# 22 units and 27 gathered blocks instead of 20 and 29, and a landing wait between groups of eight gathers

### Which function is being tuned?

```python
h = jnp.maximum(_layernorm(x), 0.0)                   # (12500, 128)
agg = segment_sum(h[src], dst, num_segments=12500)    # 200000 edges
deg = segment_sum(ones, dst, num_segments=12500)
agg = agg / jnp.maximum(deg, 1.0)[:, None]
t = relu(agg @ Wg + h @ Ws + bg)                      # 128 -> 128
t = tanh(t @ W1 + b1)                                 # 128 -> 512
t = tanh(t @ W2 + b2)                                 # 512 -> 512
return x + (t @ W3 + b3)                              # 512 -> 128
```

### What does the change do?

Two blocks go from the gathered kind to the unit kind: 27 blocks with 54 steps are gathered, 22 blocks are units. The order of periods changes with it: 18 periods of two steps and 4 of four, where there were 12 and 8. GpSimd issues 872 gathers instead of 936. Ahead of the first gather of each group of eight it waits until all eight of the group ahead have landed; the wait for free ring quarters stays. Scratch space for splitting the source indices is cut to size, because the units' share of the edges is larger.

```diff
-PB = 29
-PERIOD_STEPS = (2, 2, 4, 2, 4) * 4
+PB = 27
+PERIOD_STEPS = (2,) * 5 + (4, 2, 2, 2, 2) * 2 + (4,) + (2,) * 5 + (4,)
...
-        SPLIT = 2 * UC
+        SPLIT = 2 * (UC - FIRST_UC)
...
+            def earlier_landed(pair, q):
+
+                g = 2 * pair + q * QUARTER // GT - 1
+                if q * QUARTER % GT == 0 and g >= 0:
+                    wait_alone(pool, gathered[g % RG], 16 * GT * (g // RG + 1), issuing)
+
             def gather_quarter(pair, q):
...
                     if pair >= RG // 2:
                         wait_alone(pool, quarter_free, QUARTERS * (pair - 3) + q + 1, issuing)
+                    earlier_landed(pair, q)
                     gather_quarter(pair, q)
...
-                high, row, late, half, tenth, odd, part, code = (held[:, lo:hi] for held in split)
+                high, row, late, half, tenth, odd, part, code = (held[:, 0:hi - lo] for held in split)
```

More of the change, by code:

```diff
@@ L226, in gnn_program @@
         hval = arena[:, A_OHR:A_OHR + 4 * ROWS * (D + 2)].bitcast(F32).rearrange("p (s r d) -> p s r d", s=2, r=ROWS)
-        SPLIT = 2 * UC
+        SPLIT = 2 * (UC - FIRST_UC)
         split = [arena[:, k * SPLIT:(k + 1) * SPLIT].bitcast(I32) for k in range(8)]
-        assert 8 * SPLIT <= A_LB and FIRST_UC < UC
+        assert 8 * SPLIT <= A_LB and 2 * FIRST_UC < UC
         norm = arena[:, 0:4 * ROWS * 13].bitcast(F32)
```

### What did one profiled run look like?

The page is one execution under the profiler, slowest core; times in us unless marked ns, Lnnn a source line. Parts: engine busy times, 40 slices in busy tenths (PEclk is TensorE's granted clock), DMA queues, the critical chain, the costliest instruction groups (busy, mean ns, idle before and its releaser), DMA issues.

```text
span 1383.2 us, 26207 instructions
## 1 busy us (share of the span) xinstructions
PE 1239.7 (90%) x8920; PEld 991.1 (72%) x8920; DVE 1040.1 (75%) x2581; ACT 574.4 (42%) x1195; POOL 907.9 (66%) x948
## 2 busy tenths in 40 slices
PE   1117879999999999999999999999999999999997
PEld 1004658777878778777878778787777878777786
DVE  8898658858877878868776888778777887869440
ACT  6704142525343452525434353434534254333522
POOL 0077777777777766777777756777777757777610
PEclk9558989999999999999999999999999999999999
DMA  9431323232423233242323313232323313233210
GB/s 301 165 117 51 111 57 120 64 112 64 122 72 116 61 106 112 62 122 60 113 69 114 105 55 117 69 114 59 113 70 115 121 45 109 71 115 101 71 29 12
DMA packets 79024, 130.78 MB, mean 95 GB/s; under 512 B 20463, under 2 KB 58945, under 8 KB 74801
## 3 DMA queue, kind: packets, MB, share of 16 engines
q0 software_dynamic: 29952, 61.40, 15.6%
q1 hardware_dynamic: 48670, 66.09, 14.6%
q10 hardware_dynamic: 274, 1.60, 0.4%
HBM read 115.96 MB, written 13.05 MB: 93 GB/s over the span
## 4 chain that ended last, share of the span: by engine, by line
PE 77%; issue 6%; DVE 5%; DMA 5%; POOL 4%; ACT 3%; DVEq 0%; SPq 0%; POOLq 0%
PE banks L789 23%; PE banks L751 13%; PE banks L736 12%; PE banks L655 9%; PE banks L803 6%; PE banks L772 6%; POOL ring L593 4%; DVE arena L1468 2%; PE banks L707 2%; PE banks L761 2%; DMA arena<-unit_codes 2%; ACT arena L1011 2%; PE banks L764 1%; DMA xin<-in_x_dram 1%; PE banks L685 1%
## 5 line engine op out<-in xcount | busy, mean ns | idle before, releaser
L593 POOL DMA_INDIRECT ring<-h_table,idx_all x936 | 906.2, 968 | 412.4 <-issue 270.8
L789 PE MATMUL banks<-dense,w 128*128 128x256 f32 (+1 forms) x1568 | 415.7, 383 | 7.6 <-DMA ring<-h_table,idx_all 5.9
L1096 ACT CAST arena<-banks 128x512 f16<-128x512 f32 (+1 forms) x500 | 273.4, 580 | 136.3 <-PE banks L736 131.2
L789 PEld LDWEIGHTS banks<-dense,w 128*128 128x128 f32 x1568 | 262.9, 191 | 45.1 <-issue 8.3
L736 PE MATMUL banks<-xin,arena 128*128 128x256 f16 (+1 forms) x1960 | 270.9, 273 | 18.3 <-DVE arena L1468 13.6
L736 PEld LDWEIGHTS banks<-xin,arena 128*128 128x128 f16 (+1 forms) x1960 | 181.9, 98 | 73.4 <-DVE arena L1468 22.0
L751 PE MATMUL banks<-arena 128*128 128x257 f16 x1960 | 226.2, 273 | 7.2 <-issue 7.2
L655 PE MATMUL banks<-ring,onehot 128*128 (+1 forms) x1102 | 211.6, 278 | 17.5 <-DMA ring<-h_table,idx_all 10.9
L751 PEld LDWEIGHTS banks<-arena 128*128 128x128 f16 x1960 | 189.0, 97 | 38.4 <-issue 10.1
L1479 DVE TENSOR_SCALAR arena<-node,qd 128x256 f16<-128x256 f16 x980 | 202.8, 300 | 7.3 <-PE banks L751 6.0
L1468 DVE TENSOR_SCALAR arena<-arena,code_ptr 128x768 f16<-128x768 f16 (+1 forms) x320 | 130.5, 459 | 56.1 <-DMA arena<-unit_codes 37.9
(11 more groups left out here) (126 smaller groups left out, 931.9 us busy)
## 6 DMA issues: line engine op xcount, KB each, us to landing
arena<-unit_codes SPq DMA_DIRECT2D x20, 1568.0 KB
ring<-h_table,idx_all POOLq DMA_INDIRECT x936
xin<-in_x_dram SPq DMA_DIRECT2D x6, 1024.0 KB, 17.8
h_table<-xin SPq DMA_DIRECT2D x6, 1024.0 KB, 4.1
tblk<-h_table SPq DMA_DIRECT2D x48, 128.0 KB
xblk<-in_x_dram SPq DMA_DIRECT2D x48, 128.0 KB, 2.7
out_dram<-dense SPq DMA_DIRECT2D x48, 128.0 KB
w<-in_L_gnn_W_dram SPq DMA_DIRECT2D x1, 1024.0 KB, 7.6
```

Of the source, the lines that this page charges most:

```text
L593: nc.gpsimd.indirect_dma_start(out=ring_tiles[:, t % RING, 0:2 * D], out_offset=None, in_=table, in_offset=bass.IndirectOffsetOnAxis(ap=id ...
L789: mm = nc.tensor.matmul(l3_ps[c][:, 0:w], w2[:, q, c * P:(c + 1) * P], h2T[:, q, 0:w], start=(q == 0), stop=(q == HC - 1))
L1096: nc.scalar.copy(unit_msgs[:, 2 * pr:2 * pr + wide_of, 0:2 * D], unit_ps[pr % 2][:, 0:wide_of * 2 * D].rearrange("p (g d) -> p g d", d=2 * ...
```

### How long did it take before?

| | before |
|---|---|
| median of 3 runs | 1381.58 us (1380.69 to 1383.27) |
| the profiled execution, its own time | 1384.99 us |
| its span in the trace | 1383.2 us |
| TensorE matmul (PE) busy | 1239.7 us (90%) |
| VectorE (DVE) busy | 1040.1 us (75%) |
| GpSimd (POOL) busy | 907.9 us (66%) |
| ScalarE (ACT) busy | 574.4 us (42%) |
| mean busy share of the DMA engines by 16 queues: gathers | 15.6% |
| the same: loads, stores and broadcasts | 14.6% |

### What was expected?

GpSimd was to be the limit: 71 us to the first gather, 1417 us for 109 groups and 27 us behind them make 1515 us, beyond TensorE's 1415; 20 us for broadcasts gave 1535 us, range 1460 to 1590.

### Did it help?

New time over old: 1.1106, so slower.

With the change the kernel takes 1536.72 us (median of 8 runs, 1531.95 to 1540.07) against 1383.22 us (8 runs, 1380.69 to 1386.44) before. The ratio is 1.1106, with a 95% interval from 1.1087 to 1.1126: 11% slower. The profiled execution has a span of 1535.3 us.

What follows compares the result with a forecast made beforehand.

Steps and rivals of the forecast that it cites:

- The verdict: Whole kernel: slower by over 0.2%, given 0.95; within 0.2% 0.02, faster by over 0.2% 0.03.
- the limiting engine: Whole kernel: GpSimd becomes the limit at 1515 us, beyond TensorE's 1415 us, and TensorE stands idle.
- the place of the loss: Each group of eight gathers shows its landing, 13.0 us a group; TensorE idles mostly in the four-step periods.
- Two terms of the sum: About 3.1 us at each boundary between groups of gathers, and 20 us for landings stretched by code broadcasts.
- the tail: Behind the gathers: the last sum and last dense block take some 27 us, estimated from mean matmul costs.
- GpSimd's chain with the wait: First gather at 70.66 us, 109 groups in 1417 us, some 27 us behind them: 1515 us.
- The other chain: TensorE's work: two moved blocks add about 41 us; if it still set the pace, about 1415 to 1422 us.
- The 28 us of a unit: TensorE's cost of one unit with its placing matmuls, about 28 us, against 7.3 us for a gathered block.
- The base gap: GpSimd between groups of eight: about 3.1 us a boundary, with data landing 2.8 us after GpSimd was done.
- The contention: Code broadcasts share the DMA engines with the gathers and stretch some landings by a few us; 20 us added.

### Why was the prediction right?

The forecast was slower, 1535 us in a range from 1460 to 1590; 1536.7 us was measured. The verdict, the limiting engine and the place of the loss came as forecast. Two terms of the sum were wrong by much, in opposite directions, and the tail by less.

**The main cause is the landing wait, not the moved blocks.** It makes the landing of every group of eight gathers part of GpSimd's own chain: 108 gaps, 330.8 us. With the wait taken out and the 22 units kept, the kernel took 1421.4 us, 115 us less. With the wait asking for the group one earlier, so that ten microseconds of issuing lie between a gather and the wait for it, it took 1420.7 us: the same number of waits less one, but nothing left to wait for. So it is the exposed latency that costs, not the wait instruction; and few gathers in flight did not slow them, as the median from issue to landing is 2.5 us with the wait and without it.

**Who sets the pace changed, as forecast.** Before, TensorE was busy 123.62 us of a steady 127, and GpSimd had 73.6 us of waits for ring slots, so it was ahead, but not by much. The two largest of these rows (in all, times, longest, in us):

```profile
POOL ring L593 <- PE banks L789: 42.6, 22, 5.9
POOL ring L593 <- PE banks L655: 19.0, 25, 2.3
```

The forecast summed GpSimd's chain with the wait (1515 us) and TensorE's (1415 to 1422 us) and took the longer. In the run GpSimd waited for ring slots only 4.5 us, and set the pace until the rows had landed that TensorE waited for up to 1471.43 us. The other chain was right as well: without the wait the kernel took 1421.4 us, and the two units, less the two gathered blocks, cost 39.9 us of TensorE's busy time where 41 were forecast. (The 28 us of a unit in that sum are the 24.9 us of the two large groups, the placing by destination among them, and 2.8 us of three small ones.)

**The base gap was mis-sized, by a row misread.** The forecast took 3.1 us a boundary: 2.8 us from the end of the last gather to its landing, and 0.3 us to the next start. The median is 2.37 us. The chain's DMA row, at 163.62 us with 2.46 us, was read as following the last gather of a group, which was said to start at 162.37. But a gather starts at 163.62 too, as GpSimd's own order of time shows:

```profile
162.37 0.94 POOL L593 DMA_INDIRECT ring<-h_table,idx_all  x1 [0.30 <-issue]
163.62 0.94 POOL L593 DMA_INDIRECT ring<-h_table,idx_all  x1 [0.30 <-issue]
```

It is the seventy-second, the last of the ninth group, and the DMA row covers it: the landing is 2.46 us after its start, 1.5 us after its end. Against that, waking up was set too low: in the kernel after GpSimd needs 0.80 us from a landing to its next gather, not 0.3. 1.54 + 0.80 = 2.34 us. Over 108 boundaries the base was too high by about 108 x (3.1 - 2.37) = 79 us.

The page "DMA: Bandwidth & Descriptors" of the Trainium skill, section "Anatomy of one DMA — SWDGE (gpsimd) path", puts the fixed part of a DMA issued by GpSimd at about 2.0 us, most of it the confirmation that the last byte has landed. The trace agrees in size and is somewhat higher, with a median of 2.5 us from issue to landing for one of these gathers; how that time splits, no run here shows.

**The contention was mis-sized the other way.** The forecast added 20 us for landings stretched by the code broadcasts. The gaps' sum less 108 times their median is 330.8 - 108 x 2.37 = 75 us. With the broadcasts cut to one group of codes in 49, 56.5 us of the gaps went, and 53.5 us of the span with them; what causes the rest of the 75 was not tried. A group of eight takes some 13 us and a broadcast 6.7 to 9.2 us to land, so most broadcasts meet a boundary: 18 of the 22 were followed within 8 us by the start of a gap of over 4 us. There were 19 such gaps in all, and the thin broadcast left one.

The same page of the Trainium skill, section "Issuing engines are not separate DMA queues", says that DMAs of all issuing engines run on the same 16 DMA engines and interleave. The run with thin broadcasts is in line with that: it changed nothing on GpSimd's queue, and GpSimd's gaps shrank.

**The tail was short by 10 us, and not GpSimd's.** The forecast gave 27 us from the last landing to the end, and had counted a gap of 3.1 us behind the last gather as well: 30 us, where from the end of the last gather to the end of the span there were 40.3. It took TensorE to be waiting for the last gather. In the run TensorE had other work ahead of the last sum, whose one-hot matmuls it ran at 1510.64 us, some 16 us after the last gather's end; from 1471.43 us on it waited for no gather any more, and TensorE set the end.

Together: base -79, contention +55, tail +10, and about +14 us of small ones (a gather's mean of 975 ns, not 968; the gaps inside groups with the ring slots, 242 us, not 236.5; the start; rounding). They cancel, so that the sum meets the span of 1535.3 us is luck in the parts. A misreading of the gap by itself would have shown up as a miss of 5%.

**Moving two blocks was right beside the wait, and wrong without it.** With the wait alone on the old split the kernel took 1615.6 us; the move takes eight groups (64 gathers) off the chain that sets the pace and so gains 79 us. Nearly all of that is the gathers themselves (59.6 us in the profiled runs) and the gaps inside groups (17.9 us); the landings gave only 4.8 us, because the 108 gaps left were longer on average (3.06 us) than the 116 (2.89 us). Without the wait the move adds 39 us to TensorE, which sets the pace there. The sign of one half of the change hangs on the other half.

### What carries over to other kernels?

A wait of an issuing engine on its own last transfers adds what is left of a landing behind its issue, and a wake-up, to its chain each time, whatever its busy share says; here 108 of them made an engine that was 66% busy the slowest. A wait for the transfers one batch further back cost nothing here, where a batch's issue took 10 us and a landing 2.4 to 7, so if a bound on what is in flight is wanted, take that. Size such a gap from the start of the last issue, and ask which large transfers will meet it, since a landing that was hidden yesterday hid its contention too.

### What did the runs show of the hardware that was not expected?

A landing that meets a broadcast is stretched by more than had been allowed for (with the broadcasts cut to one group of codes in 49, 56.5 us of the gaps went, where 20 had been allowed): on average the DMA engines were busy only 26% of a two-step stretch, and yet the gaps went from 2.25 up to 7.05 us.

GpSimd's wake-up after a landing (0.80 us) is more than the gap between two gathers (0.30 us). What it consists of, no run here shows.

TensorE pays for its waits twice. In the kernel after its granted clock has a mean of 0.935, against 0.966 without the wait, and the same 9328 matmuls were busy 1298.5 us instead of 1279.6. The stretches around one wait for the ring show it (columns as above):

```profile
466.00:474.00 8.00, 0.00 (x0) 0.00 (x0) 0.25 (x2) 0.35 (x1) 4.72 (x5) 0.74 0.17 50
474.00:479.00 5.00, 4.34 (x12) 2.88 (x13) 0.00 (x0) 0.00 (x0) 3.54 (x4) 0.50 0.13 39
479.00:484.00 5.00, 5.00 (x46) 4.01 (x44) 0.99 (x5) 2.05 (x5) 3.78 (x5) 0.90 0.29 79
```

TensorE runs nothing for 8 us, the granted clock falls on the way (a mean of 0.74), the 5 us behind it run at 0.50, the lower of its two levels (1.2 GHz and not 2.4), and in the next 5 us the clock is back for most of the time. While GpSimd set the pace, that cost nothing at the end. Behind the last wait, where TensorE set it, it did: from 1471 to 1480 us the granted clock had a mean of 0.68, and the matmuls from 1471.43 to 1477.34 took 5.9 us, where the same ones at full clock took 3.06 us (288.91 to 291.97).

The chain of the page is to be read with care where two engines run side by side:

```profile
PE 48%; POOL 21%; issue 14%; DMA 11%; ACT 3%; DVE 3%; DVEq 0%; POOLq 0%; SPq 0%
```

It gives TensorE 48%, it seems because it passes to TensorE where a ring signal comes within GpSimd's usual 0.30 us (15 times), and then stays there. The list of waits (4.5 us for ring slots in the whole run) and the run with the thin broadcasts (56.5 us of gaps, 53.5 us of time) show that GpSimd set the pace, up to the last 64 us.
